# Layer 1's residual kept in PSUM: x added by an identity product, the feed-forward's down products accumulated onto it with gated weights

### Which function is being tuned?

```python
mod = silu(c) @ wmod                     # 6 rows of 256: sa, ca, ga, sb, cb, gb
ga, gb = (sign(g) * max(abs(g), 0.25) for g in (ga, gb))
h = layernorm(x) * (1 + ca) + sa
o = groupnorm((softmax(q1 k1) - lam * softmax(q2 k2)) @ v) * gn_w + gn_b
x = x + ga * (o @ Wo)
h = layernorm(x) * (1 + cb) + sb
x = x + gb * ((silu(h @ w_gate.T) * (h @ w_up.T)) @ w_down.T)   # 1024 inner columns
```

### What was edited?

x is added to the attention's y by products with the identity, in the PSUM banks of y (5 and 6 now). The statistics and the normalization read that sum from PSUM, and the down products of the feed-forward accumulate onto it. For that the down weights must carry the gate: the gate of this part is computed during the attention, GpSimd multiplies the 256 down columns of each of the 8 tiles by it after the last scaling of the group norm, ScalarE rounds them and GpSimd takes the rest. The earlier splits of those tiles cover 512 columns only. There are 8 raw slots instead of 7. The gate's product stands in the place of four products of zeros, and other fillers are moved. The output's halves are copied out of PSUM by VectorE and ScalarE and are written from two queues.

```diff
-RAW_SLOTS = 7
+RAW_SLOTS = 8
...
+def gate_quarter(pe, c, mo, j):
+
+    pe.wait_ge(mo.gate_in, 16 * mo.gate_pieces)
+    k, at = j % KD, slice((j // KD) * P, (j // KD + 1) * P)
+    mm = pe.matmul(c.ps[:, mo.gate_bank, at], c.cond_wide[:, mo.layer, k, :],
+                   c.wmod[:, k, mo.gate_base + at.start:mo.gate_base + at.stop], start=(k == 0), stop=(k == KD - 1))
+    if j == 2 * KD - 1:
+        mm.then_inc(mo.sems.gate_product, 1)
...
+        s.banks = (4, 3) if i == 3 else (4, 5)
...
-def norm_vector(v, c, s, wait_x, between=None):
+def norm_vector(v, c, s, wait_x, between=None, of=None):
 
     sems, i = s.sems, s.i
+    x = of or (lambda t: c.x[:, t, :])
     for t in range(BT):
         wait_x(t)
         v.sem_inc(c.passed)
-        v.bn_stats(c.stats[:, t, :], c.x[:, t, :]).then_inc(sems.counted, 1)
+        v.bn_stats(c.stats[:, t, :], x(t)).then_inc(sems.counted, 1)
...
-            mm = pe.transpose(c.ps[:, 4 + half, t * P:(t + 1) * P], c.xn[:, t, half * P:(half + 1) * P], c.ident)
+            mm = pe.transpose(c.ps[:, s.banks[half], t * P:(t + 1) * P], c.xn[:, t, half * P:(half + 1) * P], c.ident)
...
+def add_x_tensor(pe, c, bank):
+
+    for t in range(BT):
+        pe.matmul(c.ps[:, bank(t), 0:D], c.ident, c.x[:, t, :], start=False, stop=False, skip_group_check=True)
...
+UP = slice(0, 2 * KD * P)
+DOWN = slice(2 * KD * P, WT)
+
+
+def columns_of(t):
+
+    return slice(0, WT) if t < MOE_TILES else UP
+
+
+def down_gate(g, w, i, mo):
+
+    t = MOE_TILES + i
+    if i == 0:
+        g.wait_ge(mo.sems.gate_ready, mo.i + 1)
+    g.wait_ge(w.raw_in[t % RAW_SLOTS], 16 * (t // RAW_SLOTS + 1))
+    down = w.raw[:, t % RAW_SLOTS, DOWN]
+    g.tensor_tensor(down, down, mo.gate[:], ALU.mult).then_inc(w.down_gated, 1)
+
+
+def down_hi(a, w, i):
+    t = MOE_TILES + i
+    a.wait_ge(w.down_gated, i + 1)
+    a.activation(w.hi[t % W_SLOTS][:, DOWN], w.raw[:, t % RAW_SLOTS, DOWN], ACT.Copy).then_inc(w.down_hi, 1)
+
+
+def down_lo(g, w, i):
+    t = MOE_TILES + i
+    g.wait_ge(w.down_gated, i + 1)
+    g.wait_ge(w.down_hi, i + 1)
+    g.tensor_tensor(w.lo[t % W_SLOTS][:, DOWN], w.raw[:, t % RAW_SLOTS, DOWN], w.hi[t % W_SLOTS][:, DOWN].bitcast(F32),
+                    ALU.subtract).then_inc(w.down_lo, 1)
...
-        eng.activation(w.hi[t % W_SLOTS][:], w.raw[:, t % RAW_SLOTS, :], ACT.Copy).then_inc(w.hi_done, 1)
+        eng.activation(w.hi[t % W_SLOTS][:, at], w.raw[:, t % RAW_SLOTS, at], ACT.Copy).then_inc(w.hi_done, 1)
...
-def y_bank(t):
-
-    return (5, 7)[t]
+def y_bank(m, t):
+
+    return (5, 7)[t] if m.weigh else y1_bank(t)
...
+    if not m.weigh:
+        pe.wait_ge(w.down_lo, n - m.first + 1)
...
-        mm = pe.matmul(c.ps[:, y_bank(t), 0:D], a[:, n % 2, t * P:(t + 1) * P], b[:, 2 * KD * P:],
-                       start=(n == m.first and e == 0), stop=(n == m.last and e == 2), skip_group_check=True)
+        mm = pe.matmul(c.ps[:, y_bank(m, t), 0:D], a[:, n % 2, t * P:(t + 1) * P], b[:, 2 * KD * P:],
+                       start=(m.weigh and n == m.first and e == 0), stop=(n == m.last and e == 2),
+                       skip_group_check=True)
...
-LAMBDA_AT = 5
+LAMBDA_AT, GATE1_AT = 6, 2
...
-    return 4 + t
+    return 5 + t
...
+        if n == 1:
+            pe.wait_ge(next_mo.sems.gate_sized, next_mo.i + 1)
...
-        if m < -4:
+        if -9 <= m < -5:
+            gate_quarter(pe, c, next_mo, m + 9)
+        elif m < -4:
             keep_clock(pe, c, 2, 1)
...
-    keep_clock(pe, c, 2, 2)
+    add_x_tensor(pe, c, y1_bank)
...
+        if GATE1_AT <= m < GATE1_AT + GATE_STEPS:
+            gate_vector(v, c, next_mo, m - GATE1_AT)
...
+    g_.wait_ge(o.affine_done, GROUPS)
+    down_gate(g_, w, 0, next_mo)
+    down_gate(g_, w, 1, next_mo)
+    down_lo(g_, w, 0)
+    down_gate(g_, w, 2, next_mo)
+    down_gate(g_, w, 3, next_mo)
+    down_lo(g_, w, 1)
+    down_lo(g_, w, 2)
+    g_.wait_ge(h_lo_done, 2 * KD)
+    for i in range(4, FFN_TILES):
+        down_gate(g_, w, i, next_mo)
+        down_lo(g_, w, i - 1)
+    down_lo(g_, w, FFN_TILES - 1)
...
-            for t in range(BT):
-                sp.wait_ge(ffn.sems.x_added, BT + t + 1)
-                sp.dma_start(args.out[t * P:(t + 1) * P, :], c.x[:, t, :]).then_inc(out_done, 16)
+            sp.wait_ge(x_final, 1)
+            sp.dma_start(args.out[0:P, :], c.x[:, 0, :]).then_inc(out_done, 16)
...
-            keep_clock(pe, c, 2, 4)
             norm_tensor(pe, c, norm1b)
-            gate_tensor(pe, c, mo1b)
-            keep_clock(pe, c, 2, 2)
+            keep_clock(pe, c, 2, 5)
...
+            down_hi(a, w, 0)
             norm_scalar_rstd(a, c, norm1b)
+            down_hi(a, w, 1)
+            down_hi(a, w, 2)
             norm_scalar(a, c, norm1b)
             mlp_scalar_split(a, c, ffn, norm1b)
+            down_hi(a, w, 3)
             mlp_scalar_tile(a, c, ffn, ffn.first)
             for n in ffn.tiles:
                 if n + 1 <= ffn.last:
                     mlp_scalar_tile(a, c, ffn, n + 1)
                 mlp_scalar_hi(a, c, ffn, n)
+                if n - ffn.first + 4 < FFN_TILES:
+                    down_hi(a, w, n - ffn.first + 4)
+            a.wait_ge(w.used, W_TILES)
+            a.activation(c.x[:, 1, :], c.ps[:, y1_bank(1), 0:D], ACT.Copy).then_inc(x_final_act, 1)
+            a.wait_ge(x_final_act, 1)
+            a.dma_start(args.out[P:T, :], c.x[:, 1, :]).then_inc(out_done, 16)
...
-            attention1_vector(v, c, o1, negate_lambda)
-
-            add_vector(v, c, o1, lambda t: c.ps[:, y1_bank(t), 0:D])
-            norm_vector(v, c, norm1b, lambda t: v.wait_ge(o1.x_added, t + 1))
+            attention1_vector(v, c, o1, negate_lambda, mo1b)
+
+            norm_vector(v, c, norm1b, lambda t: v.wait_ge(o1.y_done, t + 1), of=lambda t: c.ps[:, y1_bank(t), 0:D])
             modulation_vector(v, c, mo1b)
             norm_vector_h(v, c, norm1b)
             mlp_vector_split(v, c, ffn, norm1b)
-            mlp_vector(v, c, ffn, mo1b)
-            add_gated_vector(v, c, ffn, mo1b)
+            mlp_vector(v, c, ffn, None)
+            v.wait_ge(ffn.sems.first_done, ffn.i + 1)
+            v.tensor_copy(c.x[:, 0, :], c.ps[:, y1_bank(0), 0:D]).then_inc(x_final, 1)
```

More of the change, by code:

```diff
@@ L243, in norm_vector @@
         v.wait_ge(sems.rstd_done, BT * i + t + 1)
-        v.tensor_scalar(c.xn[:, t, :], c.x[:, t, :], c.moments[:, t, 0:1], c.rstd[:, t:t + 1],
+        v.tensor_scalar(c.xn[:, t, :], x(t), c.moments[:, t, 0:1], c.rstd[:, t:t + 1],
                         ALU.subtract, ALU.mult).then_inc(sems.xn_done, 1)
@@ L270, in norm_scalar @@
     a.wait_ge(s.sems.turned, s.i + 1)
-    a.activation(c.h[:, 0, :], c.ps[:, 4, 0:T], ACT.Identity, scale=s.mo.scale[:, 0:1], bias=s.mo.shift[:, 0:1])\
+    a.activation(c.h[:, 0, :], c.ps[:, s.banks[0], 0:T], ACT.Identity, scale=s.mo.scale[:, 0:1], bias=s.mo.shift[:, 0:1])\
         .then_inc(s.h_done[0], 1)
@@ L277, in norm_vector_h @@
     v.wait_ge(s.sems.turned, s.i + 1)
-    v.tensor_scalar(c.h[:, 1, :], c.ps[:, 5, 0:T], s.mo.scale[:, 1:2], s.mo.shift[:, 1:2], ALU.mult, ALU.add)\
+    v.tensor_scalar(c.h[:, 1, :], c.ps[:, s.banks[1], 0:T], s.mo.scale[:, 1:2], s.mo.shift[:, 1:2], ALU.mult, ALU.add)\
         .then_inc(s.h_done[1], 1)
@@ L473, in add_vector, with take_x_scalar @@
         v.tensor_tensor(c.x[:, t, :], c.x[:, t, :], y(t), ALU.add).then_inc(o.x_added, 1)
+def add_x_tensor(pe, c, bank):
+    for t in range(BT):
+        pe.matmul(c.ps[:, bank(t), 0:D], c.ident, c.x[:, t, :], start=False, stop=False, skip_group_check=True)
+def take_x_scalar(a, c, o, norm, bank):
+    for t in range(BT):
+        a.wait_ge(o.y_done, t + 1)
+        a.wait_ge(norm.sems.xn_done, BT * norm.i + t + 1)
+        a.activation(c.x[:, t, :], c.ps[:, bank(t), 0:D], ACT.Copy).then_inc(o.x_added, 1)
 def add_gated_vector(v, c, m, mo):
@@ L483, in add_gated_vector @@
             v.wait_ge(m.w.used, m.last + 1)
-        v.tensor_tensor(c.gated[:, t, :], c.ps[:, y_bank(t), 0:D], mo.gate[:], ALU.mult).then_inc(m.sems.gated, 1)
+        v.tensor_tensor(c.gated[:, t, :], c.ps[:, y_bank(m, t), 0:D], mo.gate[:], ALU.mult).then_inc(m.sems.gated, 1)
     for t in range(BT):
@@ L736, in weights_parts @@
     w.hi_done, w.lo_done, w.used = (sem(f"w_{n}") for n in ("hi_done", "lo_done", "used"))
+    w.down_gated, w.down_hi, w.down_lo = (sem(f"w_down_{n}") for n in ("gated", "hi", "lo"))
     return w
@@ L743, in weights_load @@
     sp.dma_start(w.raw[:, t % RAW_SLOTS, :], source[t, :, :]).then_inc(w.raw_in[t % RAW_SLOTS], 16)
+UP = slice(0, 2 * KD * P)
[19 more added lines that the diff above has]
+                    ALU.subtract).then_inc(w.down_lo, 1)
 def weights_hi(eng, w, t, by_scalar):
+    at = columns_of(t)
     eng.wait_ge(w.raw_in[t % RAW_SLOTS], 16 * (t // RAW_SLOTS + 1))
@@ L750, in weights_hi @@
     if by_scalar:
-        eng.activation(w.hi[t % W_SLOTS][:], w.raw[:, t % RAW_SLOTS, :], ACT.Copy).then_inc(w.hi_done, 1)
```

(16 more changed lines are left out.)

### What did one profiled run look like?

How to read it: one execution, slowest core, us unless ns; L and a number is a source line. 1 busy time by engine, 2 the same in 40 slices (tenths; PEclk the granted TensorE clock), 3 DMA queues, 4 the chain that set the end, 5 groups by cost and what they waited for, 6 DMA issues and landing times.

```text
span 183.2 us, 3901 instructions; the slowest of 8 cores (182.0 to 183.2 us)
## 1 busy us (share of the span) xinstructions
PE 170.3 (93%) x1359; PEld 135.1 (74%) x1359; DVE 127.7 (70%) x351; ACT 106.1 (58%) x231; POOL 88.7 (48%) x95
## 2 busy tenths in 40 slices
PE   7798999899899999999999999898999888999991
PEld 2355897546499999999999797564665555789991
DVE  5628796764779999777768888798554676645543
ACT  4316958594367676677775439717568872154340
POOL 8601899550008888888884066654455830000000
PEclk9999999999999999999999999999999999999999
DMA  4899985270002799989740000000000000000001
GB/s 115 210 304 311 314 285 178 88 263 0 0 0 82 177 293 214 316 236 301 192 124 4 0 2 0 0 1 6 1 4 1 4 0 2 4 2 0 4 0 57
DMA packets 9123, 18.74 MB, mean 102 GB/s; under 512 B 1392, under 2 KB 4240, under 8 KB 9104
## 3 DMA queue, kind: packets, MB, share of 16 engines
q1 hardware_dynamic: 8816, 18.15, 33.6%
q10 hardware_dynamic: 288, 0.34, 0.6%
HBM read 18.19 MB, written 0.26 MB: 101 GB/s over the span
## 4 chain that ended last, share of the span: by engine, by line
PE 73%; ACT 8%; DVE 7%; DMA 5%; issue 4%; SPq 1%; POOL 1%; DVEq 0%; ACTq 0%; POOLq 0%
PE ps L819 24%; PE ps L873 12%; PE ps L1183 6%; DMA wmod<-in_wmod 4%; PE ps L106 3%; PE ps L307 3%; PE ps L152 2%; PE ps L595 2%; PE ps L1172 2%; PE ps L608 2%; PE ps L549 2%; PE ps L583 2%; PE ps L1133 2%; PE ps L1216 2%; PE ps L433 2%
## 5 line engine op out<-in xcount | busy, mean ns | idle before, releaser
L759 POOL TENSOR_TENSOR w_lo<-w_raw,w_hi 128x768 fp32r<-128x768 f32 x30 | 55.5, 1852 | 29.1 <-ACT w_hi L751 21.5
L819 PE MATMUL ps<-q_rows,w_hi 128*128 128x256 f32 x240 | 44.5, 284 | 0.0
L819 PEld LDWEIGHTS ps<-q_rows,w_hi 128*128 128x128 f32 x240 | 37.4, 192 | 0.4 <-issue 0.4
L819 PE MATMUL ps<-q_rows,w_lo 128*128 128x256 f32 x120 | 33.7, 283 | 0.0
L873 PE MATMUL ps<-w_hi,q_rows 128*128 128x256 f32 x120 | 25.9, 286 | 0.0
L751 ACT ACTIVATE w_hi<-w_raw 128x768 fp32r<-128x768 f32 x24 | 20.1, 846 | 7.3 <-PE ps L873 7.3
L819 PEld LDWEIGHTS ps<-q_rows,w_lo 128*128 128x128 f32 x120 | 23.0, 192 | 0.0
L873 PEld LDWEIGHTS ps<-w_hi,q_rows 128*128 128x128 f32 x120 | 20.5, 191 | 0.2
L884 ACT ACTIVATE probs<-ps 128x256 f32<-128x256 f32 x30 | 11.5, 384 | 12.3 <-PE ps L819 12.3
L106 PE MATMUL ps<-warm 128*128 128x512 bf16 x53 | 17.1, 422 | 1.3 <-DVE warm L1771 1.3
L1445 POOL TENSOR_SCALAR_AFFINE_SELECT probs<-probs 128x256 f32<-128x256 f32 (+1 forms) x24 | 11.7, 490 | 13.3 <-ACT probs L1286 13.2
(11 more groups left out here) (175 smaller groups left out, 341.7 us busy)
## 6 DMA issues: line engine op xcount, KB each, us to landing
w_raw<-in_w_tiles SPq DMA_DIRECT2D x30, 384.0 KB, 5.0
wmod<-in_wmod SPq DMA_DIRECT2D x8, 256.0 KB, 5.5
w_attn<-in_w_attn SPq DMA_DIRECT2D x3, 512.0 KB, 8.2
wmod<-in_wmod SPq DMA_DIRECT2D x1, 1024.0 KB, 11.3
w_attn<-in_w_attn SPq DMA_DIRECT2D x1, 768.0 KB, 8.0
x_tokens<-in_x ACTq DMA_DIRECT2D x1, 256.0 KB, 3.1
w_attn<-in_w_attn SPq DMA_DIRECT2D x1, 256.0 KB, 8.3
q_rows<-max_rows SPq DMA_DIRECT2D x16, 2.0 KB
```

Of the source, the lines that this page charges most:

```text
L759: g.tensor_tensor(w.lo[t % W_SLOTS][:], w.raw[:, t % RAW_SLOTS, :], w.hi[t % W_SLOTS][:].bitcast(F32), ALU.subtract)\
L819: mm = pe.matmul(c.ps[:, up_bank(n), part * T:(part + 1) * T], a[:, at:at + P], b[:, k, :], start=(first and e == 0), stop=(last and e == ...
```

### How long did it take before?

| what | value |
|---|---|
| median of 3 executions (lowest to highest) | 184.81 us (184.8 to 184.93) |
| the profiled execution | 185.03 us, span of its slowest core 183.2 us |
| spans of the 8 cores | 182.0 to 183.2 us |
| busy in the span | PE 93%, DVE 70%, ACT 58%, POOL 48% |

### Did it help?

Change in run time: -0.35%.

| | before | changed |
|---|---|---|
| median (lowest to highest) of 22 executions each | 184.89 us (184.41 to 190.07) | 184.29 us (183.81 to 184.65) |
| ratio, 95% interval | | 0.9965 (0.9957 to 0.9974) |
| the profiled execution | 185.03 us, span 183.2 us | 183.86 us, span 181.9 us |
| spans of the 8 cores | 182.0 to 183.2 us | 181.3 to 181.9 us |

0.60 us gained; 1.5 us were forecast, and 184.29 lies just above the range. Cores of one run differ by up to 1.4 us in when they are through layer 0's attention, before anything changed, so the profiles are compared leg by leg, each leg being the median over the 8 cores. The legs are differences of starts in the timelines, except that the last product counts to its end.

The account below looks back on a forecast made before the run. From 157 us one chain sets the end: second layer norm, feed-forward products that leave TensorE no gap, output. 184.81 - 0.65 - 0.95 + 0.1, given as 183.2, plus 0.1 for GpSimd made 183.3 us, range 182.6 to 184.2.

Parts of the forecast that it names:

- The adds go, and the norm starts 0.65 us earlier: Second layer norm: statistics start when the adds did; 0.65 us saved, not 0.77, as y's second half is ready later.
- Nothing else in the norm changes: Second layer norm: unstated; the sum had no term for normalizations that take longer on x in PSUM.
- 0.1 us for GpSimd beside VectorE in the norm: Second layer norm: GpSimd working beside VectorE was taken to add 0.1 us.
- TensorE can follow: Second layer norm: without four fillers the modulation products end at about 159.16 us, and transposes fit there instead of at 159.87.
- The identity products fill a wait and cost nothing: Before 153.55 us: four identity products on TensorE, about 1.0 us, fill a wait and cost nothing.
- GpSimd's sixteen operations lie off the path: Down weights: first tile ready about 2.2 us after 156.3; later ones cost 1.5 us a tile against 2.16 of products.
- The attention has room for 1.7 us of gate steps: Attention: VectorE, busy 12.69 of 22.00 us, has room for 1.7 us of gate steps.
- The tail is 0.95 us shorter, less 0.1 for writes that overlap: Kernel's end: two parallel copies of about 0.4 us end near 179.87, 0.95 us less; overlapping writes may give back 0.1.
- The term for the overlap: Kernel's end: the two output writes overlap wholly and may give back 0.1 us of the gain.
- The sum: Whole kernel: 184.81 - 0.65 - 0.95 + 0.1, given as 183.2 us, then 0.1 added for GpSimd: 183.3 us.

Follow-up runs that it names:

- second set: The changed kernel run again as it is, against the kernel before: 184.25 us against 185.05, ratio 0.9953 (0.9939 to 0.9967).

### Why was the forecast right in kind and 0.7 to 0.9 us too large?

The change makes the kernel 0.60 us faster (184.89 to 184.29, ratio 0.9965, 0.9957 to 0.9974; 0.80 us in a second set). **The main cause of the gain is the shorter tail**: from the last product to the end 3.81 us became 2.98 us in one profile of the changed kernel and 3.10 in another, because two copies side by side replace two multiplies and two adds in a row. **The main cause of the shortfall is in two places**: the second layer norm gave 0.28 us instead of 0.65, of which 0.27 us is VectorE normalizing x from PSUM more slowly than from SBUF (1.00 us against 0.74 for its two instructions); and 0.23 us was lost at a gate step in layer 1's attention, far from where the change was aimed.

By the medians over the cores, the changes of the stretches are -0.55 + 0.27 in the norm, +0.23 at the gate step, -0.71 in the tail (as profiled beside the second set), and -0.04 in all else (-0.14 at the end of the experts, +0.04 in the attention, +0.06 in the products). They sum to -0.80 us, the gain of the second set. With the -0.83 of the tail in the first profile the sum is -0.92 or -0.93, against 0.60 in the first set; each profile is one execution, and the tail, 2.93 to 3.27 us in five profiles of kernels that have it in the same form, is known no better than that.

Point by point:

- *The adds go, and the norm starts 0.65 us earlier.* The mechanism was right: statistics start straight from the products, and the leg to the normalization fell from 6.09 to 5.54 us. Of the 0.65 us, 0.55 were real. The term had taken 0.12 us off for the second half of y, which is ready later than the first, and the two statistics did take 0.86 us instead of 0.74. The missing 0.1 us stands ahead of them: VectorE was idle for 0.90 us before the first one, where it had been idle for 0.79 us before the first add. Why is open.
- *Nothing else in the norm changes.* This step failed; the prediction didn't say it, but its sum has no term for it. The sum kept the normalizations at the length they had on x in SBUF (0.74 us for two). From PSUM they took 1.00 us, and the transposes of the second half wait for them: +0.26 us. The likelier suspect, GpSimd multiplying weights beside VectorE, is cleared: with GpSimd silent in that stretch they took 1.00 us all the same. With one half copied to SBUF first, that half took 0.47 us, the other 0.53, and the products came 0.09 us earlier. The kernel before held the price: scaling 128x256 from PSUM with two per-partition operands took 0.54 us there (half of h), and the same kind of instruction from SBUF 0.41 us. The prediction's 0.1 us for GpSimd beside VectorE in the norm covers part of this loss, but by luck: its cause was another. The Trainium skill, "VectorE: DVE Perf Modes", section on the errata, also gives a PSUM source a larger fixed cost per instruction; its figures, 120 against 58 cycles at 0.96 GHz, come to 0.065 us as an estimate, and the trace shows 0.13 us, so the measured number stands.
- *TensorE can follow.* Right: its modulation products ended 0.24 us before the transposes began (158.44 and 158.68 us on core 1), and the transposes started when VectorE let them.
- *The identity products fill a wait and cost nothing.* Right: they took 1.03 us, and TensorE still waited 0.18 us behind them on core 1.
- *GpSimd's sixteen operations lie off the path.* Right where the prediction looked: the products of the feed-forward took 17.67 us with them and 17.61 before, and 17.67 again when all of this work began 6 us later.
- *The earlier splits of 512 columns instead of 768 were not weighed at all.* This is the second failure. Less work moved an instruction into the way of another: ScalarE rounds tile 26 in 0.62 us instead of 0.83, so GpSimd starts its split 0.17 us ahead of VectorE's last gate step instead of 0.04 us behind it. The step, 0.43 us before, took 1.38 us, ending when the split had. With GpSimd held back until the step was done, and nothing else altered, the step took 0.42 us, the way from h to the first maximum of the scores was 13.11 us again instead of 13.34, and the kernel took 183.82 us, beside 185.13 for the kernel before. The first trace held this too: a gate step in layer 0 took 0.83 us there, and likewise ended 0.28 us after the split that it had started in. The Trainium skill, "SBUF — State Buffer", section "Who interferes with whom", states this as a rule: a VectorE instruction with two SBUF inputs and a GpSimd instruction that reads SBUF exclude each other, and the one that issues first holds the port for its whole length. The trace agrees: the gate step reads both inputs from SBUF and ended only after the split had, while the rotation's first step, which reads one input from PSUM, took 0.56 us inside a split and 0.55 us without one.
- *The attention has room for 1.7 us of gate steps.* Right but for 0.04 us, by which its leg grew.
- *The tail is 0.95 us shorter, less 0.1 for writes that overlap.* Nearly right: 0.83 us in one profile and 0.71 in the other (and 0.54 to 0.88 over the five with this tail). The term for the overlap was probably too small: ScalarE's write landed 2.0 to 2.6 us after its issue, those of before after 1.8 to 2.0.
- *The sum.* It was also added wrongly: 184.81 - 0.65 - 0.95 + 0.1 is 183.31 and not 183.2, and with the 0.1 for GpSimd 183.4. The terms so gave 1.4 us; the legs, with the tail of the second set, gave 0.8. The difference is 0.37 in the norm, 0.14 in the tail, 0.23 at the gate step, less the 0.1 that GpSimd didn't cost and 0.04 in other legs.

The first set of executions shows 0.60 us gained and the second 0.80; the intervals of their ratios (0.9957 to 0.9974 and 0.9939 to 0.9967) overlap, so this needs no cause. What stays open: how much the two parallel writes slow each other. The small gain at the end of the experts (0.14 us) was seen in every profile of the changed form (the last 23 down products take 2.85 us instead of 2.98 in the chain of core 0); why wasn't tried.

### What carries over to other kernels?

When an operand moves from SBUF to PSUM, reprice every instruction that reads it, from a row of the same kernel that already reads PSUM in that form: 0.13 us per 128x256 instruction here, on a path that hoped for 0.65. When an instruction on GpSimd is made shorter or earlier, look at what VectorE does in that moment: an instruction with both inputs in SBUF that came 0.17 us behind it waited for all of it. A single wait that lets VectorE's short instruction go first gave back 0.23 us.

### What was not expected of the hardware?

- A 0.43 us VectorE instruction with two SBUF inputs took 1.38 us behind a 1.27 us GpSimd split that had started 0.17 us earlier. In the opposite order, 0.04 us apart, VectorE lost nothing, and GpSimd's 768-column split took 2.06 us where its mean is 1.85.
- Normalization of 128x256 from PSUM, two in a row: 1.00 us; from SBUF: 0.74 us. Silence on GpSimd changed nothing in the first.
- Two 128 KB writes issued 0.08 us apart from two queues landed after up to 2.2 and 2.6 us; 0.4 us apart from one queue, after 1.8 to 2.2 us (median of the two on each core), and 1.8 to 2.0 us in the kernel before.
